# Quantization chains interleaved two by two, and halo copies cut into four groups, in a BitNet feed-forward kernel

## The chip, the cores and the metric

The kernel runs on all 8 NeuronCores of one Trainium2 chip. Every core takes one of the 8 sequences of 4096 tokens and does the same work on it; the cores exchange nothing. The metric is the device time of the slowest core in microseconds (us). Before the change the median of 3 runs is 12127.04 us (12123.81 to 12132.24).

## The reference, cut to what matters

A retention attention layer is followed by a feed-forward layer; the change touches the second alone. Cut to it:

```python
def act_quant(x):                       # one scale per token
    scale = 127.0 / clip(max(abs(x), axis=-1), 1e-05)
    return clip(round(x * scale), -128, 127) / scale

def weight_quant(w):                    # -1, 0 or 1 times one scale
    scale = 1.0 / clip(mean(abs(w)), 1e-05)
    return clip(round(w * scale), -1, 1) / scale

def ffn(x):                             # x: tokens x 1024, layer-normed
    h = act_quant(x) @ weight_quant(w1).T          # tokens x 4096
    h = conv3_over_tokens(h, conv_w) + conv_b      # each channel by itself
    h = silu(h)
    return act_quant(h) @ weight_quant(w2).T       # tokens x 1024

x = x + layernorm(attention(layernorm(x)))
x = x + layernorm(ffn(layernorm(x)))
```

The convolution has three taps, over the tokens before, at and after: at the edge of a tile of tokens it needs one column of the tile to the left and one of the tile to the right, the halo.

## The kernel before, in words

The program has three stages one behind the other: the attention layer, the quantization and transposition of the weights, and the feed-forward layer. All of the change lies in the third. It works on 16 windows (`NW`) of 256 tokens. `emit_mm1(n)` and `emit_tail(n)` write the instructions of window n into one list for each engine, and each engine runs its list in order. The lists are written in the order `emit_mm1(0)`, `emit_mm1(1)`, halo, `emit_tail(0)`, `emit_mm1(2)`, halo, `emit_tail(1)` and so on.

**`emit_mm1(n)`** loads 256 tokens (`X1T`), and for each half of 128 tokens (`jj`) normalizes them (`LN3F`), quantizes them on VectorE (`XQTM`), transposes them on TensorE and copies them back (`XQFM`). The quantization goes over two pieces of 512 columns: scale (L1020), cast to int32 (L1029), subtract (L1032), compare and add (L1037), shift and scale (L1042). Then come 32 groups (`hfc`) of 8 matmuls with 256 columns (L1081), each group evicted by ScalarE into `HT` (L1088), which holds for each of the 32 channel chunks 256 columns between two halo columns.

**The halo** between `emit_mm1(n)` and `emit_tail(n - 1)` is two VectorE copies over all 32 chunks (L1397, L1400). They wait for the last eviction of window n; the first instruction of the convolution waits for them. Before the last window a memset of the right halo (L1413) stands in their place, and waits for the output DMA of window 14.

**`emit_tail(n)`** has four parts. The convolution: for each chunk ScalarE makes the first tap (L1116), VectorE the other two (L1121, L1127), ScalarE the silu (L1134). The maximum: ScalarE takes absolute values (L1150), VectorE folds them (L1164), and a short chain turns the result into the scales (`SBCS`). The second matmul, called mm2 here: for each of 16 pairs of chunks (`pr`) VectorE runs five steps over 512 columns (L1274, L1279, L1282, L1285, L1288) that write `HQ`, and TensorE runs 8 matmuls of 512 columns on it (L1309). And the layer norm with the output DMA.

`UU`, `IA` and `HQ` have two halves of 512 columns each, and pair `pr` uses half `pr % 2`. The first step of pair `pr` therefore waits for the last matmul of pair `pr - 2`:

```python
            if pr >= 2:
                wl.append(mm_last[pr - 2])
```

`Plan.op` puts an explicit drain ahead of an instruction when it reads or writes what an instruction since the last drain wrote, or writes what one read. These drains are no rows of the trace; they show in the distance between two starts.

Of the kernel before, what the change touches and what calls it, by code (L numbers as in the profile page):

```python
# [12 lines left out]
ALU = mybir.AluOpType  # L13
# [179 lines left out]
def build_program(T=4096):  # L193
    assert T % 256 == 0
    NB = T // 128
    NW = T // 256
# [703 lines left out]
    HQ = ABQ  # L900
# [20 lines left out]
    def hmid(ht, c, a, bcol):  # L921
        return ht[:, c * 258 + a:c * 258 + bcol]

    mz_ms = None
    for c in range(32):
        mz_ms = p.op("V", lambda v, c=c: v.memset(hmid(HT0, c, 0, 1), 0.0),
                     writes=("HT0",), inc=(c == 31))

# [6 lines left out]
    m2done = {}  # L935

    def emit_mm1(n):
# [12 lines left out]
        for jj in range(2):  # L950
# [55 lines left out]
            ln3_reads = []  # L1006
            for sp_ in range(2):
                st = sp_ * 512
                lf = LN3F[:, st:st + 512]
                uu = UU[:, st:st + 512]  # L1010
                ia = IA[:, st:st + 512]
                rr = ia
                uwl = None
                if sp_ == 0:
                    uwl = [sc_ms]
                    prev_key = (n, 0) if jj == 1 else (n - 1, 1)
                    if prev_key in xq_evs:
                        uwl.append(xq_evs[prev_key])
                u_ms = p.op("V", lambda v, lf=lf, uu=uu, so=so:
                            v.tensor_scalar(  # L1020
                                uu, lf, stats[:, so + 6:so + 7], 0.5,
                                op0=ALU.mult, op1=ALU.add),
                            reads=(("LN3F", st, st + 512),
                                   ("stats", so + 6, so + 7)),
                            writes=(("UU", st, st + 512),), wait=uwl,
                            inc=(sp_ == 1))
                if sp_ == 1:
                    ln3_reads.append(u_ms)
                p.op("V", lambda v, uu=uu, ia=ia: v.tensor_copy(ia, uu),  # L1029
                     reads=(("UU", st, st + 512),),  # L1030
                     writes=(("IA", st, st + 512),))
                p.op("V", lambda v, uu=uu, ia=ia: v.tensor_tensor(  # L1032
                    uu, uu, ia, op=ALU.subtract),
                    reads=(("UU", st, st + 512), ("IA", st, st + 512)),
                    writes=(("UU", st, st + 512),))
                p.op("V", lambda v, uu=uu, ia=ia, rr=rr:
                     v.scalar_tensor_tensor(  # L1037
                         rr, uu, 0.0, ia, op0=ALU.is_ge, op1=ALU.add),
                     reads=(("UU", st, st + 512), ("IA", st, st + 512)),
                     writes=(("IA", st, st + 512),))  # L1040
                xq_ms = p.op("V", lambda v, rr=rr, st=st, so=so:
                             v.tensor_scalar(  # L1042
                                 XQTM[:, st:st + 512], rr, -1.0,
                                 stats[:, so + 7:so + 8],
                                 op0=ALU.add, op1=ALU.mult),
                             reads=(("IA", st, st + 512),
                                    ("stats", so + 7, so + 8)),
                             writes=(("XQTM", st, st + 512),),
                             inc=(sp_ == 1))
# [24 lines left out]
        for hfc in range(32):  # L1074
# [18 lines left out]
            slot_free[si] = lastev  # L1093
        mm1_ev[n] = lastev

    def emit_tail(n):
# [9 lines left out]
        add2_ms = {}  # L1106
        for c in range(32):
            s4 = c % 2
# [5 lines left out]
            if c >= 2:  # L1114
# [23 lines left out]
                wait=[a_ms], inc=True)  # L1138

# [119 lines left out]
        for pr in range(16):  # L1259
            s2 = pr % 2  # L1260
            st = s2 * 512
            uu = UU[:, st:st + 512]
            ia = IA[:, st:st + 512]
            rr = RR[:, st:st + 512]
            luu = ("UU", st, st + 512)
            lia = ("IA", st, st + 512)
            lrr = lia
            lhq = ("ABQ", st, st + 512)
            wl = [sil_ms[2 * pr + 1]]
            if pr == 0:  # L1270
                wl.append(sbc_ms)
            if pr >= 2:
                wl.append(mm_last[pr - 2])
            p.op("V", lambda v, pr=pr, uu=uu: v.tensor_tensor(  # L1274
                uu, htv[:, 2 * pr:2 * pr + 2, 1:257], SBCS[:],
                op=ALU.mult),
                reads=((htn, 2 * pr * 258, (2 * pr + 2) * 258), "RMA"),
                writes=(luu,), wait=wl)
            p.op("V", lambda v, uu=uu, ia=ia: v.tensor_scalar(  # L1279
                ia, uu, 0.5, None, op0=ALU.add),  # L1280
                reads=(luu,), writes=(lia,))
            p.op("V", lambda v, uu=uu, ia=ia: v.scalar_tensor_tensor(  # L1282
                uu, uu, 0.5, ia, op0=ALU.add, op1=ALU.subtract),
                reads=(luu, lia), writes=(luu,))
            p.op("V", lambda v, uu=uu, ia=ia, rr=rr: v.scalar_tensor_tensor(  # L1285
                rr, uu, 0.0, ia, op0=ALU.is_ge, op1=ALU.add),
                reads=(luu, lia), writes=(lia,))
            hq_ms = p.op("V", lambda v, rr=rr, st=st: v.tensor_scalar(  # L1288
                HQ[:, st:st + 512], rr, -1.0, None, op0=ALU.add),
                reads=(lrr,), writes=(lhq,), inc=True)  # L1290
            last = None
            for ci in range(2):
                c = 2 * pr + ci
                for jj2 in range(2):
                    for g_i in range(2):
                        si = m2slots[jj2 * 2 + g_i]
                        wlm = None
                        if ci == 0 and jj2 == 0 and g_i == 0:
                            wlm = [hq_ms]
                            if c == 0:  # L1300
                                if ffo_done.get(n - 1) is not None:
                                    wlm.append(ffo_done[n - 1])
                                for s_ in (3, 4, 5):
                                    if slot_free[s_] is not None:
                                        wlm.append(slot_free[s_])
                        if c == 0 and si == 2 and wlm is None:
                            wlm = [sbc_ms]
                        last = p.op("T", lambda t, si=si, c=c, jj2=jj2,
                                    g_i=g_i, st=st: t.matmul(  # L1309
                                        slot(si),  # L1310
                                        HQ[:, st + (c % 2) * 256 + jj2 * 128:
                                           st + (c % 2) * 256 +
                                           (jj2 + 1) * 128],
                                        W2T[:, c * 1024 + g_i * 512:
                                            c * 1024 + (g_i + 1) * 512],
                                        start=(c == 0), stop=(c == 31)),
                                    reads=(lhq, "WBIG"), writes=("PS",),
                                    wait=wlm,
                                    inc=(ci == 1 and jj2 == 1 and g_i == 1))
            mm_last[pr] = last  # L1320
# [68 lines left out]
    for n in range(1, NW):  # L1389
        emit_mm1(n)  # L1390
        prevHT, curHT = HTS[(n - 1) % 2], HTS[n % 2]
        pl = prevHT.rearrange("p (c e) -> p c e", e=258)
        cl = curHT.rearrange("p (c e) -> p c e", e=258)
        wl = [mm1_ev[n], mm1_ev[n - 1]]
        if n == 1:
            wl.append(mz_ms)
        p.op("V", lambda v, pl=pl, cl=cl: v.tensor_copy(  # L1397
            pl[:, :, 257:258], cl[:, :, 1:2]),
            reads=(HTnm[n % 2],), writes=(HTnm[(n - 1) % 2],), wait=wl)
        h2 = p.op("V", lambda v, pl=pl, cl=cl: v.tensor_copy(  # L1400
            cl[:, :, 0:1], pl[:, :, 256:257]),
            reads=(HTnm[(n - 1) % 2],), writes=(HTnm[n % 2],), inc=True)
        halo_ms[n - 1] = h2
        emit_tail(n - 1)

    lastHT = HTS[(NW - 1) % 2]
    ll = lastHT.rearrange("p (c e) -> p c e", e=258)
    wl = [mm1_ev[NW - 1]]
    if NW >= 2:
        wl.append(win_out_dma[NW - 2])  # L1410
    else:
        wl.append(mz_ms)
    hz = p.op("V", lambda v, ll=ll: v.memset(ll[:, :, 257:258], 0.0),  # L1413
              writes=(HTnm[(NW - 1) % 2],), wait=wl, inc=True)
    halo_ms[NW - 1] = hz
    emit_tail(NW - 1)

# [48 lines left out]
```

How the kernel before makes its waits and increments, by code:

```python
    def wait(self, eng, ms):  # L94
        if ms is None:
            return
        if isinstance(ms, MS):
            ms = [ms]
        for m in ms:
            if m is None:
                continue
            sem = self.sems[m.eng]
            val = m.val
            if m.eng in ("SPd", "Pd"):
                val = self.e[m.eng[:-1]].dma_val
            self._emit(eng, lambda obj, s=sem, v=val: obj.wait_ge(s, v))
# [86 lines left out]
def build_program(T=4096):  # L193
# [506 lines left out]
        xw = [ln2_ms]  # L700
        if b >= 1:
            xw.append(x1_dma[b - 1])
        x1_ms = p.op("V", lambda v, x1b=x1b, xb=xb: v.tensor_add(
            x1b, xb, ln2b[:]),
            reads=("xt", "ln2b"), writes=("x1t",), wait=xw, inc=True)
        blk_end_V[b] = x1_ms
        x1_dma[b] = p.dma("SP", dx1[b * 128:(b + 1) * 128, :], x1b,
                          wait=[x1_ms], sem="x1d")
    p.op("SP", lambda s, v=p.e["SP"].dma_val: s.wait_ge(sems["SPd"], v))
    p.op("P", lambda g, v=p.e["P"].dma_val: g.wait_ge(sems["Pd"], v))
    for k in ("xd0", "xd1", "td", "x1d"):
        p.op("SP", lambda sp, k=k, v=p.dsem.get(k, 0): sp.wait_ge(
# [162 lines left out]
    p.dma("SP", W1T.rearrange("p (c n) -> p c n", n=4096),
          dw1t.rearrange("(c p) n -> p c n", p=128), wait=[last_store])
    p.dma("SP", W2T.rearrange("p (c n) -> p c n", n=1024),
          dw2t.rearrange("(c p) n -> p c n", p=128))
    p.op("SP", lambda s, v=p.e["SP"].dma_val: s.wait_ge(sems["SPd"], v))
    p.op("P", lambda g, v=p.e["P"].dma_val: g.wait_ge(sems["Pd"], v))
```

## Time and profile before

| | |
|---|---|
| median of 3 runs | 12127.04 us (12123.81 to 12132.24) |
| the profiled execution's own time | 12120.38 us |
| span of its slowest core (core 5) | 12118.8 us; the 8 cores: 12102.6 to 12118.8 us |
| mean granted TensorE clock, each core | 1.00 |
| PE, busy over the span | 6701.4 us (55%) |
| DVE | 3107.4 us (26%) |
| ACT | 1564.9 us (13%) |
| feed-forward stage | begins at some 6360 us; 361 us per window |

PE is TensorE's matmuls, PEld its weight loads, DVE is VectorE, ACT ScalarE. The shares are means over stages that have different limits. A window of the third stage is a row of phases of which each has its own engine: in the window taken here as the example, mm1 is at 7628 to 7751 us, convolution at 7751 to 7820, maximum and scales to 7842, mm2 from 7842 to 7933, and output, load and normalization to the next mm1 at 7989.

### The profile page before, as it was taken

How to read it: one execution, taken by the hardware profiler on the slowest of the kernel's cores; microseconds unless marked ns; L12 is line 12 of the kernel's file. 1: busy time of each engine (PE TensorE's matmuls, PEld its weight loads, DVE VectorE, ACT ScalarE, POOL GpSimd, SP SyncE). 2: the span in 40 equal slices, each digit the busy share in tenths (PEclk: the TensorE clock that was granted, in tenths of full speed). 3: DMA queues.
4: the chain of work that ended last, by engine and by line, in shares of the span. 5: the costliest groups of instructions: out<-in, count | busy, mean ns of one | idle time of the engine just before them, and what ended most of it. 6: DMA issues, size and time to landing. Idle time of an engine off the chain costs nothing. (4 is left out here: it accounts for less than half of the span.)

```text
span 12118.8 us, 69415 instructions; the slowest of 8 cores (12102.6 to 12118.8 us)
## 1 busy us (share of the span) xinstructions
PE 6701.4 (55%) x14923; PEld 1591.2 (13%) x14923; DVE 3107.4 (26%) x5745; ACT 1564.9 (13%) x2642; POOL 264.1 (2%) x427
## 2 busy tenths in 40 slices
PE   3666666666666666664226445456445446545545
PEld 0111111111111111111001001111101111101110
DVE  1112111211111121212431332222333222333224
ACT  0010000000000000000011111211111111111121
POOL 0000000000000000000000000000000000000000
DMA  4000000000000000001540000000000000000000
GB/s 72 6 11 11 6 10 11 11 6 11 11 11 6 11 11 11 6 11 44 150 152 2 7 7 0 7 7 7 7 7 3 5 7 7 7 7 7 0 7 7
DMA packets 125284, 208.16 MB, mean 17 GB/s; under 512 B 78210, under 2 KB 78402, under 8 KB 121794
## 3 DMA queue, kind: packets, MB, share of 16 engines
q1 hardware_dynamic: 107026, 119.75, 3.1%
q0 software_dynamic: 17904, 83.96, 2.6%
q8 instruction: 189, 3.10, 0.1%
q14 instruction: 165, 1.35, 0.0%
HBM read 170.10 MB, written 50.33 MB: 18 GB/s over the span
## 5 line engine op out<-in xcount | busy, mean ns | idle before, releaser
L418 PE MATMUL PS<-WBIG,ln 128*128 128x512 bf16 x3072 | 1862.7, 606 | 298.8 <-ACT ln L395 45.9
L1081 PE MATMUL PS<-XQFM,WBIG 128*128 128x256 bf16 x4096 | 1608.3, 393 | 364.3 <-ACT XQFM L1063 22.2
L1309 PE MATMUL PS<-WBIG,ABQ 128*128 128x512 bf16 x2048 | 1242.2, 607 | 243.8 <-DVE ABQ L1288 74.6
L1181 PE MATMUL PT<-IDENT,RMB 128*128 128x128 bf16 x32 | 8.8, 275 | 1358.4 <-DVE RMB L1172 1357.1
L671 PE MATMUL PS<-WBIG,og 128*128 128x512 bf16 x1024 | 620.4, 606 | 125.7 <-ACT og L659 45.3
L1081 PEld LDWEIGHTS PS<-XQFM,WBIG 128*128 128x128 bf16 x4096 | 428.3, 105 | 1542.6 <-issue 1542.6
L547 DVE TENSOR_TENSOR Ab<-PS,MASKB 128x256 bf16<-128x256 f32 x256 | 108.8, 425 | 1773.0 <-PE PS L535 1763.5
L418 PEld LDWEIGHTS PS<-WBIG,ln 128*128 128x128 bf16 x3072 | 321.3, 105 | 1830.0 <-issue 1830.0
L1058 PE MATMUL PT<-IDENT,XQTM 128*128 128x128 bf16 x256 | 73.0, 285 | 810.5 <-DVE XQTM L1042 792.5
L1397 DVE COPY HT<-HT 128x32 bf16<-128x32 bf16 x15 | 3.6, 238 | 1906.6 <-ACT HT L1088 1906.6
L653 PE MATMUL PT<-IDENT,og 128*128 128x128 bf16 x512 | 146.0, 285 | 514.9 <-DVE og L640 475.3
L1088 ACT ACTIVATE HT<-PS 128x256 bf16<-128x256 f32 x512 | 198.4, 387 | 1763.7 <-PE PS L1081 1763.7
L390 PE MATMUL PT<-IDENT,ln 128*128 128x128 bf16 x256 | 72.6, 284 | 637.7 <-ACT ln L380 619.7
L1121 DVE SCALAR_TENSOR_TENSOR A0B<-HT,CW,A0B 128x256 f32<-128x256 bf16 x512 | 248.2, 485 | 582.4 <-ACT A0B L1116 582.4
L1309 PEld LDWEIGHTS PS<-WBIG,ABQ 128*128 128x128 bf16 x2048 | 214.3, 105 | 1268.3 <-issue 1268.3
L1274 DVE TENSOR_TENSOR UU<-HT,RMA 128x512 f32<-128x512 bf16 x256 | 177.1, 692 | 617.9 <-PE PS L1309 520.5
L854 PE MATMUL PT<-IDENT,WTERN 128*128 128x128 bf16 x512 | 146.6, 286 | 289.8 <-DVE WTERN L836 157.7
L1116 ACT ACTIVATE A0B<-HT,CB,CW 128x256 f32<-128x256 bf16 x512 | 299.7, 585 | 18.0 <-DVE HT L1400 12.3
L1134 ACT ACTIVATE HT<-A0B 128x256 bf16<-128x256 f32 x512 | 214.5, 419 | 658.7 <-DVE A0B L1127 658.7
L565 PE MATMUL PS<-vtm,Ab 128*128 128x128 bf16 x512 | 145.2, 284 | 248.5 <-DVE Ab L547 217.6
L659 ACT ACTIVATE og<-PT 128x1024 bf16<-128x1024 bf16 x64 | 65.5, 1024 | 1607.8 <-PE PT L653 1607.8
L679 DVE BATCH_NORM_STATS2 bn<-PS 128x6 f32<-128x512 f32 x32 | 22.4, 699 | 943.1 <-PE PS L671 943.1
(169 smaller groups left out, 5082.9 us busy)
## 6 DMA issues: line engine op xcount, KB each, us to landing
WSTG<-w POOLq DMA_DIRECT2D x64, 512.0 KB, 3.8
WSTG<-w POOLq DMA_DIRECT2D x16, 2048.0 KB, 9.0
xt<-x SPq DMA_DIRECT2D x32, 512.0 KB, 4.6
x1s<-x1t SPq DMA_DIRECT2D x32, 512.0 KB, 3.0
X1T<-x1s SPq DMA_DIRECT2D x16, 1024.0 KB, 4.8
y<-X1T SPq DMA_DIRECT2D x16, 1024.0 KB, 3.9
ctab<-costab SPq DMA_DIRECT2D x32, 256.0 KB, 4.5
stab<-sintab SPq DMA_DIRECT2D x32, 256.0 KB, 4.6
```

What stands on the lines that cost most here:

```text
L418: coff=coff: t.matmul(slot(si), ln1fm[:, c * 128:(c + 1) * 128], Wsrc[:, c * wmul + coff:c * wmul + coff + 512], start=(c == 0), stop=(c = ...
L565: sf=(b == 0): t.matmul(slot(osi)[:, hh * 128:(hh + 1) * 128], Ab[:, reg * 512 + hh * 128: reg * 512 + (hh + 1) * 128], vtm[:, hx * 128:(h ...
L653: tms = p.op("T", lambda t, bank=bank, hh=hh, c=c: t.transpose(bank[:, hh * 128:(hh + 1) * 128], og[:, c * 128:(c + 1) * 128], IDENT[:]), ...
L671: wms2 = p.op("T", lambda t, si=si, c=c, g_i=g_i: t.matmul(slot(si), og[:, c * 128:(c + 1) * 128], WO[:, c * 1024 + g_i * 512:c * 1024 + ( ...
L854: t.transpose(bank[:, k * 128:(k + 1) * 128], WTERN[:, c * 128:(c + 1) * 128], IDENT[:]),
L1081: mms = p.op("T", lambda t, si=si, c=c, hfc=hfc: t.matmul(slot(si)[:, 0:256], W1T[:, c * 4096 + hfc * 128:c * 4096 + (hfc + 1) * 128], XQF ...
L1088: lastev = p.op("S", lambda s, si=si, hfc=hfc, HT=HT: s.activation(hmid(HT, hfc, 1, 257), slot(si)[:, 0:256], AF.Identity), reads=("PS",), ...
L1116: t0 = p.op("S", lambda s, c=c, a0=a0, HT=HT: s.activation(a0, hmid(HT, c, 0, 256), AF.Identity, scale=CW[:, c * 3:c * 3 + 1], bias=CB[:, ...
L1121: p.op("V", lambda v, c=c, a0=a0, HT=HT: v.scalar_tensor_tensor(a0, hmid(HT, c, 1, 257), CW[:, c * 3 + 1:c * 3 + 2], a0, op0=ALU.mult, op1 ...
L1134: sil_ms[c] = p.op("S", lambda s, c=c, a0=a0, HT=HT: s.activation(hmid(HT, c, 1, 257), a0, AF.Silu), reads=(l0,), writes=((htn, c * 258 + ...
L1274: p.op("V", lambda v, pr=pr, uu=uu: v.tensor_tensor(uu, htv[:, 2 * pr:2 * pr + 2, 1:257], SBCS[:], op=ALU.mult), reads=((htn, 2 * pr * 258 ...
L1309: g_i=g_i, st=st: t.matmul(slot(si), HQ[:, st + (c % 2) * 256 + jj2 * 128: st + (c % 2) * 256 + (jj2 + 1) * 128], W2T[:, c * 1024 + g_i * 512:
```

## The change

Three things are different; what is computed is the same.

1. In `emit_mm1`, the quantization's loop is turned inside out: for each of the five steps, both pieces.
2. In `emit_tail`, the loop over 16 pairs becomes one over 8 groups (`pg`) of two pairs: for each of the five steps both pairs, then the 16 matmuls of both. Which buffer half a pair uses and what it waits for stay.
3. The two halo copies over 32 chunks become four times two copies over 8 chunks, in the convolution's loop at chunks 0, 8, 16 and 24. Each waits for the eviction of the last of its 8 chunks alone. The memset before the last window stands in the convolution's loop of that window and waits for nothing.

```diff
+        for c in range(32):
+            if c % 8 == 0:
+                g = c // 8
+                if nxtv is not None:
+                    p.op("V", lambda v, g=g, nxtv=nxtv: v.tensor_copy(
+                        htv[:, g * 8:(g + 1) * 8, 257:258],
+                        nxtv[:, g * 8:(g + 1) * 8, 1:2]),
+                        reads=(HTnm[(n + 1) % 2],), writes=(htn,),
+                        wait=[evac_ms[(n + 1, g * 8 + 7)]])
+                    hl_last = p.op("V", lambda v, g=g, nxtv=nxtv:
+                                   v.tensor_copy(
+                                       nxtv[:, g * 8:(g + 1) * 8, 0:1],
+                                       htv[:, g * 8:(g + 1) * 8, 256:257]),
+                                   reads=(htn,),
+                                   writes=(HTnm[(n + 1) % 2],),
+                                   wait=[evac_ms[(n, g * 8 + 7)]],
+                                   inc=(g == 3))
+                elif g == 0:
+                    p.op("V", lambda v: v.memset(htv[:, :, 257:258], 0.0),
+                         writes=(htn,))
...
+        if nxtv is not None:
+            halo_ms[n + 1] = hl_last
...
-        for pr in range(16):
-            s2 = pr % 2
+        for pg in range(8):
+            for step in range(5):
+                for k in range(2):
+                    pr = 2 * pg + k
+                    st = k * 512
...
+                    if step == 0:
+                        wl = [sil_ms[2 * pr + 1]]
+                        if pr == 0:
+                            wl.append(sbc_ms)
+                        if pr >= 2:
+                            wl.append(mm_last[pr - 2])
...
+            for k in range(2):
+                pr = 2 * pg + k
+                st = k * 512
...
+                            if ci == 0 and jj2 == 0 and g_i == 0:
+                                wlm = [hq_ms[pr]]
...
+                mm_last[pr] = last
```

**VectorE's order in mm2.** Before, from the first pair of a window on. HT0, HT1 are the two `HT` buffers, RMA holds the scales (`SBCS`), ABQ is `HQ`; sem_S is ScalarE's semaphore, sem_T TensorE's, the wait for `mm_last`.

```order
L1274 TENSOR_TENSOR UU<-HT0,RMA 128x512 [waits sem_S]
L1279 TENSOR_SCALAR IA<-UU 128x512
L1282 SCALAR_TENSOR_TENSOR UU<-UU,IA 128x512
L1285 SCALAR_TENSOR_TENSOR IA<-UU,IA 128x512
L1288 TENSOR_SCALAR ABQ<-IA 128x512
L1274 TENSOR_TENSOR UU<-HT0,RMA 128x512 [waits sem_S]
L1279 TENSOR_SCALAR IA<-UU 128x512
L1282 SCALAR_TENSOR_TENSOR UU<-UU,IA 128x512
L1285 SCALAR_TENSOR_TENSOR IA<-UU,IA 128x512
L1288 TENSOR_SCALAR ABQ<-IA 128x512
L1274 TENSOR_TENSOR UU<-HT0,RMA 128x512 [waits sem_S,sem_T]
```

After, at the same place (x2 is two instructions in a row, one for each pair):

```order
L1307 TENSOR_TENSOR UU<-HT0,RMA 128x512 [waits sem_S] x2
L1314 TENSOR_SCALAR IA<-UU 128x512 x2
L1319 SCALAR_TENSOR_TENSOR UU<-UU,IA 128x512 x2
L1325 SCALAR_TENSOR_TENSOR IA<-UU,IA 128x512 x2
L1331 TENSOR_SCALAR ABQ<-IA 128x512 x2
L1307 TENSOR_TENSOR UU<-HT0,RMA 128x512 [waits sem_S,sem_T] x2
```

The second pair's first step, with its wait for TensorE, has moved ahead of the first pair's other four steps. TensorE's and ScalarE's orders in the whole program are the same as before.

**VectorE's order at the turn from mm1 to the convolution.** Before, the end of the quantization of window 1 and the tail of window 0:

```order
L1037 SCALAR_TENSOR_TENSOR IA<-UU,IA 128x512
L1042 TENSOR_SCALAR XQTM<-IA,stats 128x512
L1397 COPY HT0<-HT1 128x32 [waits sem_S,sem_V]
L1400 COPY HT1<-HT0 128x32
L1121 SCALAR_TENSOR_TENSOR A0B<-HT0,CW,A0B 128x256 [waits sem_S]
```

After, from the same quantization on; the fence's last two rows stand again at chunks 8, 16 and 24:

```order
L1035 TENSOR_TENSOR UU<-UU,IA 128x512 x2
L1040 SCALAR_TENSOR_TENSOR IA<-UU,IA 128x512 x2
L1046 TENSOR_SCALAR XQTM<-IA,stats 128x512 x2
L1120 COPY HT0<-HT1 128x8 [waits sem_S]
L1126 COPY HT1<-HT0 128x8 [waits sem_S]
```

The copies are a quarter as wide, and ScalarE's first convolution instruction no longer waits for those of its own window.

## Rows read from the trace of the kernel before

**Rows 1.** Groups of instructions, whole run: busy us, mean ns, idle before, releasers.
```profile
L1081 PE MATMUL PS<-XQFM,WBIG 128*128 128x256 bf16 x4096 | 1608.3, 393 | 364.3 <-ACT XQFM L1063 22.2
L1309 PE MATMUL PS<-WBIG,ABQ 128*128 128x512 bf16 x2048 | 1242.2, 607 | 243.8 <-DVE ABQ L1288 74.6
...
L1274 DVE TENSOR_TENSOR UU<-HT,RMA 128x512 f32<-128x512 bf16 x256 | 177.1, 692 | 617.9 <-PE PS L1309 520.5 <-ACT RMA L1252 97.4
```

**Rows 2.** Busy by stretch: PE, PEld, DVE, ACT, POOL, clock, DMA (mm1, mm2).
```profile
7628.00:7751.00 123.00, 100.52 (x256) 26.77 (x256) 0.06 (x1) 12.54 (x33) 0.00 (x0) 1.00 0.00 0
7845.00:7933.00 88.00, 77.02 (x127) 13.29 (x127) 43.71 (x75) 0.00 (x0) 0.00 (x0) 1.00 0.00 0
```

**Rows 3.** Instructions in time at the start of mm2: start, duration, what, idle.
```profile
7841.60 0.69 DVE L1274 TENSOR_TENSOR UU<-HT,RMA 128x512 f32<-128x512 bf16 x1 [6.05 <-ACT RMA L1252]
7842.37 0.43 DVE L1279 TENSOR_SCALAR IA<-UU 128x512 int32<-128x512 f32 x1
7842.88 0.69 DVE L1282 SCALAR_TENSOR_TENSOR UU<-UU,IA 128x512 f32<-128x512 f32 x1
7843.65 0.69 DVE L1285 SCALAR_TENSOR_TENSOR IA<-UU,IA 128x512 int32<-128x512 f32 x1
7844.42 0.43 DVE L1288 TENSOR_SCALAR ABQ<-IA 128x512 bf16<-128x512 int32 x1
7844.76 0.69 DVE L1274 TENSOR_TENSOR UU<-HT,RMA 128x512 f32<-128x512 bf16 x1
7845.48 0.10 PEld L1309 LDWEIGHTS PS<-WBIG,ABQ 128*128 128x128 bf16 x1 [4.97 <-issue]
...
7851.01 0.69 DVE L1274 TENSOR_TENSOR UU<-HT,RMA 128x512 f32<-128x512 bf16 x1 [3.03 <-PE PS L1309]
...
7853.81 0.43 DVE L1288 TENSOR_SCALAR ABQ<-IA 128x512 bf16<-128x512 int32 x1
...
7856.52 0.10 PEld L1309 LDWEIGHTS PS<-WBIG,ABQ 128*128 128x128 bf16 x1 [0.61 <-issue]
7856.53 0.69 DVE L1274 TENSOR_TENSOR UU<-HT,RMA 128x512 f32<-128x512 bf16 x1 [2.29 <-PE PS L1309]
```

**Rows 4.** Instructions in time, quantization ahead of mm1, first half of the tokens.
```profile
7603.21 0.49 DVE L1020 TENSOR_SCALAR UU<-LN3F,stats 128x512 f32<-128x512 f32 x1 [1.34 <-POOL stats L1000]
...
7605.81 0.49 DVE L1042 TENSOR_SCALAR XQTM<-IA,stats 128x512 bf16<-128x512 int32 x1
7606.21 0.48 DVE L1020 TENSOR_SCALAR UU<-LN3F,stats 128x512 f32<-128x512 f32 x1
...
7608.82 0.49 DVE L1042 TENSOR_SCALAR XQTM<-IA,stats 128x512 bf16<-128x512 int32 x1
7609.23 0.69 DVE L954 BATCH_NORM_STATS2 bn<-X1T 128x6 f32<-128x512 f32 x1
7609.53 0.10 PEld L1058 LDWEIGHTS PT<-IDENT,XQTM 128*128 128x128 bf16 x1 [36.77 <-issue]
...
7609.83 0.68 DVE L957 BATCH_NORM_STATS2 bn<-X1T 128x6 f32<-128x512 f32 x1
```

**Rows 5.** Instructions in time, from mm1 into the convolution.
```profile
7750.38 0.39 ACT L1088 ACTIVATE HT<-PS 128x256 bf16<-128x256 f32 x1 [3.43 <-PE PS L1081]
7750.94 0.24 DVE L1397 COPY HT<-HT 128x32 bf16<-128x32 bf16 x1 [127.10 <-ACT HT L1088]
...
7751.58 0.60 ACT L1116 ACTIVATE A0B<-HT,CB,CW 128x256 f32<-128x256 bf16 x1 [0.81 <-DVE HT L1400]
...
7754.85 0.48 DVE L1121 SCALAR_TENSOR_TENSOR A0B<-HT,CW,A0B 128x256 f32<-128x256 bf16 x1 [1.15 <-ACT A0B L1116]
```

**Rows 6.** Instructions in time, before the convolution of the last window, VectorE and ScalarE.
```profile
11913.27 1.23 DVE L1371 TENSOR_TENSOR X1T<-X1T,FFO 128x1024 f32<-128x1024 f32 x1 [1.47 <-ACT FFO L1365]
11918.71 0.09 DVE L1413 MEMSET HT<- 128x32 bf16 x1 [4.22 <-DMA y<-X1T]
...
11918.89 0.60 ACT L1116 ACTIVATE A0B<-HT,CB,CW 128x256 f32<-128x256 bf16 x1 [5.72 <-DVE HT L1413]
```

More of the change, by code:

```diff
@@ L922, in hmid @@
         return ht[:, c * 258 + a:c * 258 + bcol]
[L924 to L927, printed above, removed]
     mm1_ev = {}
@@ L935, in build_program @@
     m2done = {}
+    evac_ms = {}
+    mz_ms = None
+    for c in range(32):
+        mz_ms = p.op("V", lambda v, c=c: v.memset(hmid(HT0, c, 0, 1), 0.0),
+                     writes=("HT0",), inc=(c == 31))
+    halo_ms[0] = mz_ms
     def emit_mm1(n):
@@ L1005, in emit_mm1 @@
             xq_ms = None
[L1006 to L1041, printed above, removed]
-                             v.tensor_scalar(
[L1043 to L1049, printed above, removed]
@@ new lines, in emit_mm1 @@
+            sl = lambda st: (("UU", st, st + 512), ("IA", st, st + 512))
+            for step in range(5):
+                for sp_ in range(2):
+                    st = sp_ * 512
+                    lf = LN3F[:, st:st + 512]
+                    uu = UU[:, st:st + 512]
+                    ia = IA[:, st:st + 512]
+                    if step == 0:
+                        uwl = None
+                        if sp_ == 0:
+                            uwl = [sc_ms]
+                            prev_key = (n, 0) if jj == 1 else (n - 1, 1)
+                            if prev_key in xq_evs:
+                                uwl.append(xq_evs[prev_key])
+                        p.op("V", lambda v, lf=lf, uu=uu, so=so:
+                             v.tensor_scalar(
+                                 uu, lf, stats[:, so + 6:so + 7], 0.5,
+                                 op0=ALU.mult, op1=ALU.add),
+                             reads=(("LN3F", st, st + 512),
+                                    ("stats", so + 6, so + 7)),
+                             writes=(("UU", st, st + 512),), wait=uwl)
+                    elif step == 1:
+                        p.op("V", lambda v, uu=uu, ia=ia:
+                             v.tensor_copy(ia, uu),
+                             reads=(("UU", st, st + 512),),
+                             writes=(("IA", st, st + 512),))
+                    elif step == 2:
+                        p.op("V", lambda v, uu=uu, ia=ia: v.tensor_tensor(
+                            uu, uu, ia, op=ALU.subtract),
+                            reads=sl(st), writes=(("UU", st, st + 512),))
+                    elif step == 3:
+                        p.op("V", lambda v, uu=uu, ia=ia:
+                             v.scalar_tensor_tensor(
+                                 ia, uu, 0.0, ia, op0=ALU.is_ge,
+                                 op1=ALU.add),
+                             reads=sl(st), writes=(("IA", st, st + 512),))
+                    else:
+                        xq_ms = p.op("V", lambda v, ia=ia, st=st, so=so:
+                                     v.tensor_scalar(
+                                         XQTM[:, st:st + 512], ia, -1.0,
+                                         stats[:, so + 7:so + 8],
+                                         op0=ALU.add, op1=ALU.mult),
+                                     reads=(("IA", st, st + 512),
+                                            ("stats", so + 7, so + 8)),
+                                     writes=(("XQTM", st, st + 512),),
+                                     inc=(sp_ == 1))
@@ L1093, in emit_mm1 @@
             slot_free[si] = lastev
+            evac_ms[(n, hfc)] = lastev
         mm1_ev[n] = lastev
@@ L1106, in emit_tail @@
         add2_ms = {}
+        nxtv = None
+        if n + 1 < NW:
+            nxtv = HTS[(n + 1) % 2].rearrange("p (c e) -> p c e", e=258)
+        hl_last = None
         for c in range(32):
+            if c % 8 == 0:
[17 more added lines that the diff above has]
+                         writes=(htn,))
             s4 = c % 2
@@ L1258, in emit_tail @@
         mm_last = {}
-        for pr in range(16):
-            s2 = pr % 2
[L1261 to L1320, printed above, removed]
@@ L1390, in build_program @@
         emit_mm1(n)
[L1391 to L1403, printed above, removed]
-        emit_tail(n - 1)
[L1406 to L1415, printed above, removed]
+        emit_tail(n - 1)
     emit_tail(NW - 1)
```

67 lines of the change are left out of this document (added).

## The prediction

> **What bounds the kernel now.** I read the page's shares first: PE 55%, DVE 26%, ACT 13%. They name no bound, since the feed-forward stage is a row of phases that wait for each other. So I read by phase.
>
> In mm1 and mm2 TensorE is the bound. In the stretches of one window it is busy 100.5 of 123 us and 77.0 of 88 us, and the weight loads fill most of the rest; DVE is busy in half of mm2 [rows 2]. In time, mm2 goes like this: VectorE's first step of a pair starts at 7851.01 and the next pair's at 7856.53, just when TensorE begins its next 8 matmuls (weight load at 7856.52). So eight matmuls take 5.52 us, 0.69 each, and the period is theirs. VectorE's five steps take 3.24 us (7851.01 to 7853.81 + 0.43 = 7854.24), and TensorE needs their result only at 7856.52: 2.28 us of slack for each pair [rows 3]. VectorE idles 617.9 us ahead of this step, 520.5 of it released by the matmuls [rows 1]. This overlap is all that the two halves of `HQ` buy: VectorE fills one while TensorE reads the other.
>
> Outside the matmul phases, VectorE and ScalarE set the pace, and TensorE waits: there a shorter VectorE chain is worth its whole length.
>
> The granted clock is 1.00 in mm1 and mm2 [rows 2]. Yet 256 more columns cost 607 - 393 = 214 ns [rows 1], 0.84 ns a column, which is the pace of the lower level, 1.2 GHz. So idle time that the change may put between matmuls has no faster pace to take from them.
>
> **mm2, the large term.** The wait of pair 2pg+1 is for the last matmul of pair 2pg-1. Before, it stood behind all five steps of pair 2pg. Now it stands behind step 0 of pair 2pg alone, and steps 1 to 4 of *both* pairs are queued behind it on VectorE. It is released when all 16 matmuls of the group before are done, and TensorE then has nothing: its next matmul waits for `HQ` of pair 2pg, four steps away. VectorE and TensorE, side by side before, now take turns, at 7 borders between 8 groups in each window.
>
> The gap at one border is the VectorE chain from that release to the first `HQ`. Spacings [rows 3]: with a drain between, a 0.69 us step is followed after 0.77 (7841.60 to 7842.37, 7842.88 to 7843.65) and a 0.43 us step after 0.51 (7842.37 to 7842.88). With no dependence between, the next starts before the first's recorded end: 0.43 is followed after 0.34 (7844.42 to 7844.76), and 0.69 after 0.60 (7609.23 to 7609.83 [rows 4]). So a drain costs 0.17 us. Interleaved, the drain stands only between steps:
>
> - step 0 of the second pair: 0.77
> - step 1, both: 0.34 + 0.51
> - step 2, both: 0.60 + 0.77
> - step 3, both: 0.60 + 0.77
> - step 4 of the first pair, to its end: 0.43
>
> That is 4.79 us. Then TensorE starts. Behind `XQTM` this takes 7609.53 - (7608.82 + 0.49) = 0.22 us [rows 4]; behind the first `HQ` of a window it takes 7845.48 - (7844.42 + 0.43) = 0.63 us [rows 3], but there it waits for up to five semaphores in turn. At the other borders there is one. I take 0.25. The gap is 5.04 us, with ends of 5.01 and 5.42. VectorE starts when TensorE's next weight load would (0.01 us apart [rows 3]), so the whole gap is added: 7 x 16 x 5.04 = **+564.5 us** (561 to 607).
>
> At the start of a window's mm2 the first `HQ` took 7844.42 + 0.43 - 7841.60 = 3.25 us [rows 3]. Now step 0 of the first pair (0.60) and the 4.79 stand before it, 5.39: 16 x 2.14 = **+34.2 us**. The second pair is ready 0.4 us behind the first, 5 us early.
>
> The saved drains in mm2 (8 become 4 in two pairs) are in this sum; they shorten a chain which before cost nothing, because TensorE's 5.52 us hid it.
>
> **The quantization ahead of mm1.** Here TensorE idles until `XQTM` (36.77 us since its last weight load [rows 4]), and the second half of the tokens stands behind the first half's copy on ScalarE, so both halves are on the path. Before: 7603.21 to 7608.82 + 0.49, 6.10 us. Interleaved, by the same spacings (0.49 gives 0.40 without a drain, 7605.81 to 7606.21, and 0.48 + 0.08 with one): 0.40 + 0.56 + 0.34 + 0.51 + 0.60 + 0.77 + 0.60 + 0.77 + 0.40 + 0.49 = 5.44. It saves 0.66 in 32 halves: **-21.1 us**. If the drains saved nothing it would be 0.
>
> **The halo.** ScalarE's list holds all 32 evictions of the window ahead of the convolution, so an earlier copy of the first 8 chunks does not start the convolution during mm1. What goes is the 0.81 us in which ScalarE waits for the two copies [rows 5], 15 times: **-12.2 us**. The new copies at chunks 8, 16 and 24 run in the 1.15 us in which VectorE waits for ScalarE [rows 5]. A copy of 32 columns takes 0.24 us; two narrower ones with drains of 0.08 ahead take 0.64 at most, so I cost them at nothing. Uncovered they would cost 3 x 15 x 0.64 = 29 us. Their semaphores have passed long before. The first group's copies run during mm1, where VectorE waits anyway.
>
> In the last window ScalarE no longer waits 5.72 us for memset and output DMA [rows 6]. VectorE is then late next: the memset can follow at 11914.50 and not at 11918.71, 4.2 us earlier, and the first tap can be done by then. I take **-5 us**, between 4.2 and 5.7.
>
> **Sum.** 564.5 + 34.2 - 21.1 - 12.2 - 5 = +560.4 us. The profiled execution took 12120.4 us, so 12680.8; it lies 6.7 us below the median of the runs shown, by which it would be 12687.4. I predict **12684 us**.
>
> **Rivals.**
>
> *An independent instruction waits too.* The four spacings without a drain come from two short places. If in the interleaved chain each instruction waited until the one ahead was done, every spacing would be 0.77 or 0.51: the gap 0.77 + 2 x 0.51 + 4 x 0.77 + 0.43 = 5.30, and with 0.25 it is 5.55; 112 x 5.55 = 622. The start costs 0.77 + 5.30 - 3.25 = 2.82, times 16 = 45; the quantization saves nothing. 622 + 45 - 17 = +650, **12774**. Against it: the 0.34, 0.40 and 0.60 in rows 3 and 4. The Trainium skill would side with this rival (VectorE: DVE Perf Modes, The DRAIN you can't avoid): behind every instruction the pipe is flushed, and "the next op does not start until the 8-stage pipe empties". The start at 7844.76, 0.09 us ahead of the recorded end of the one before [rows 3], speaks against it here.
>
> *The restart is slow at every border.* If TensorE needs 0.63 us and not 0.25 after each gap: 112 x 0.38 = +43, **12727**. For it: the one restart behind `HQ` in rows 3. Against it: the 0.22 behind `XQTM` with its two semaphores.
>
> *The copies of the halo delay the convolution.* +29, **12713**. Against it the 1.15 us hole.
>
> *Not slower: the overlap stays.* The place is the wait of pair 2pg+1, and the mechanism is that it is released early enough for VectorE to run the chain beside the group's last 8 matmuls. TensorE would then have no gap: 34 - 21 - 12 - 5 = -4, **12119**, no change. The point from which it decides: the gap would have to be under (4 + 24) / 112 = 0.25 us for the time to stay within 0.2% (24 us). For it speaks only that VectorE has 2.28 us to spare in each pair. Against it: the wait is for the last matmul of the pair that used the second half, which is the last of the group, and in rows 3 the same wait is released just at the end of its 8 matmuls. A faster TensorE would not turn the sign either: if the columns of mm2 all went at the upper level, that would give 2048 x 0.21 = 438 us, less than 560, and no row shows the upper level.
>
> **How the numbers follow.** Forecast 78%, by itself 12660 to 12715 from the ends of restart, memset and drain. Independent instructions wait 8%; slow restart 8%; halo copies delay 3%; overlap stays 2%; something that no row shows 1%. The range 12645 to 12775 takes in all but the last two, and below the forecast allows for 0.3 us less at each border. About 0.2% is what a measurement of this kernel can tell from no change. All cases but the overlap lie over 4% above: slower 97%, same 2%, faster 1%.
>
> **What would show it.** Right: ahead of the `HQ` matmuls, idle time of TensorE released by `HQ` of about 7 x 16 x 5 us and more, in place of 74.6 us [rows 1]; mm2 at about 16 x 0.69 us busy and 5 us idle in turn, 126 us and not 88 in a window; the first `HQ` 5.4 us behind its start; windows 396 us apart, where they were 361; no wait of ScalarE for a halo copy; the spacing 0.34 between the two step-1 instructions. Wrong: a gap at the borders under 4.8 or over 5.5 us, matmuls in mm2 that are not 0.69 us apart, or a longer convolution.

## The result

The changed kernel takes 12686.97 us (median of 8 runs, 12685.03 to 12692.92); the kernel before, run beside it, 12126.68 us (8 runs, 12123.14 to 12133.08). The ratio is 1.0462 (95% interval 1.0450 to 1.0473): 560.3 us slower. Forecast were 12684 us and, as the sum of the terms, +560.4.

The two agree better than they deserve. The profiled executions can be cut at the first instruction of the feed-forward stage (the first batch-norm statistics). Before, that stage runs from 6362.5 to 12118.8 us, 5756.3 us; after, from 6380.2 to 12688.7, 6308.5 us. So the stage is 552.2 us longer. The rest lies in the two stages ahead, in which nothing is changed; over the ten profiles of this study the slowest core enters the third stage at 6362.5 to 6387.1 us. The stage's own length is therefore the sharper measure: within one profile the 8 cores enter the third stage up to some 24 us apart, and yet its length differs by 4 us at most between them (5755.2 to 5756.9 us before, 6308.1 to 6310.5 after; means 5756.2 and 6309.4). The experiments are read by it too. The slowest core's value can lie some 1.2 us from the mean of the 8 cores.

### The profile page after: what moved, and what is told of

It is laid out like the page before. It is cut to its first block and busy times, and to the rows that moved or that the text cites. A ratio compares the mean times of both kernels' runs of the same rounds, so it can differ in the third digit from the quotient of the medians.

```text
span 12688.7 us, 69042 instructions; the slowest of 8 cores (12665.8 to 12688.7 us)
## 1 busy us (share of the span) xinstructions
PE 6701.5 (53%) x14923; PEld 1590.9 (13%) x14923; DVE 3063.5 (24%) x5835; ACT 1563.0 (12%) x2642; POOL 264.7 (2%) x427
## 5 line engine op out<-in xcount | busy, mean ns | idle before, releaser
L1358 PE MATMUL PS<-WBIG,ABQ 128*128 128x512 bf16 x2048 | 1242.1, 607 | 837.4 <-DVE ABQ L1331 680.1
L1149 DVE SCALAR_TENSOR_TENSOR A0B<-HT,CW,A0B 128x256 f32<-128x256 bf16 x512 | 248.2, 485 | 1919.1 <-ACT A0B L1144 1919.0
L1307 DVE TENSOR_TENSOR UU<-HT,RMA 128x512 f32<-128x512 bf16 x256 | 176.0, 693 | 1249.4 <-PE PS L1358 1151.9
L1387 ACT ACTIVATE FFO<-PS,stats 128x512 f32<-128x512 f32 x64 | 40.5, 684 | 2095.0 <-PE PS L1358 2071.7
L1155 DVE SCALAR_TENSOR_TENSOR A0B<-HT,CW,A0B 128x256 f32<-128x256 bf16 x512 | 247.9, 484 | 40.2 <-issue 2.1
```

Source lines behind the costliest of these rows:

```text
L1149: p.op("V", lambda v, c=c, a0=a0, HT=HT: v.scalar_tensor_tensor(a0, hmid(HT, c, 1, 257), CW[:, c * 3 + 1:c * 3 + 2], a0, op0=ALU.mult, op1 ...
L1155: v.scalar_tensor_tensor(a0, hmid(HT, c, 2, 258), CW[:, c * 3 + 2:c * 3 + 3], a0, op0=ALU.mult, op1=ALU.add),
L1307: p.op("V", lambda v, pr=pr, uu=uu: v.tensor_tensor(uu, htv[:, 2 * pr:2 * pr + 2, 1:257], SBCS[:], op=ALU.mult), reads=((htn, 2 * pr * 258 ...
L1358: g_i=g_i, st=st: t.matmul(slot(si), HQ[:, st + (c % 2) * 256 + jj2 * 128: st + (c % 2) * 256 + (jj2 + 1) * 128], W2T[:, c * 1024 + g_i * 512:
```

## The profile after

The groups of instructions over the whole run, of the changed kernel (busy us, mean ns, idle before, releasers):

```profile
L1085 PE MATMUL PS<-XQFM,WBIG 128*128 128x256 bf16 x4096 | 1608.6, 393 | 364.0 <-ACT XQFM L1067 22.2
L1358 PE MATMUL PS<-WBIG,ABQ 128*128 128x512 bf16 x2048 | 1242.1, 607 | 837.4 <-DVE ABQ L1331 680.1
L1144 ACT ACTIVATE A0B<-HT,CB,CW 128x256 f32<-128x256 bf16 x512 | 299.5, 585 | 0.0
...
L1307 DVE TENSOR_TENSOR UU<-HT,RMA 128x512 f32<-128x512 bf16 x256 | 176.0, 693 | 1249.4 <-PE PS L1358 1151.9 <-ACT RMA L1283 97.5
```

TensorE does the same work in the same 607 ns a matmul as in [rows 1], but its idle time ahead of the mm2 matmuls has gone from 243.8 to 837.4 us, and what ends it is `HQ` (ABQ) from VectorE, where that had been 74.6 us. That is +593.6 us in one row. VectorE's idle time ahead of the first step has doubled too, from 617.9 to 1249.4 us: both engines wait, each for the other. ScalarE's wait ahead of the first tap, which was there before [rows 5, 6], is 0.0.

Now the start of mm2 in time (start, duration, engine, line; x2 is two instructions in a row):

```profile
7960.03 1.29 DVE L1307 TENSOR_TENSOR UU<-HT,RMA 128x512 f32<-128x512 bf16 x2 [6.06 <-ACT RMA L1283]
7961.40 0.76 DVE L1314 TENSOR_SCALAR IA<-UU 128x512 int32<-128x512 f32 x2
7962.25 1.29 DVE L1319 SCALAR_TENSOR_TENSOR UU<-UU,IA 128x512 f32<-128x512 f32 x2
7963.61 1.29 DVE L1325 SCALAR_TENSOR_TENSOR IA<-UU,IA 128x512 int32<-128x512 f32 x2
7964.98 0.76 DVE L1331 TENSOR_SCALAR ABQ<-IA 128x512 bf16<-128x512 int32 x2
...
7966.05 10.93 PE L1358 MATMUL PS<-WBIG,ABQ 128*128 128x512 bf16 x16 [6.81 <-DVE ABQ L1331]
...
7971.92 0.69 DVE L1307 TENSOR_TENSOR UU<-HT,RMA 128x512 f32<-128x512 bf16 x1 [6.18 <-PE PS L1358]
...
7977.09 0.69 DVE L1307 TENSOR_TENSOR UU<-HT,RMA 128x512 f32<-128x512 bf16 x1 [4.48 <-PE PS L1358]
7977.86 0.76 DVE L1314 TENSOR_SCALAR IA<-UU 128x512 int32<-128x512 f32 x2
7978.70 1.29 DVE L1319 SCALAR_TENSOR_TENSOR UU<-UU,IA 128x512 f32<-128x512 f32 x2
7980.06 1.29 DVE L1325 SCALAR_TENSOR_TENSOR IA<-UU,IA 128x512 int32<-128x512 f32 x2
7981.44 0.76 DVE L1331 TENSOR_SCALAR ABQ<-IA 128x512 bf16<-128x512 int32 x2
7982.07 0.10 PEld L1358 LDWEIGHTS PS<-WBIG,ABQ 128*128 128x128 bf16 x1 [5.60 <-issue]
7982.08 10.93 PE L1358 MATMUL PS<-WBIG,ABQ 128*128 128x512 bf16 x16 [5.09 <-DVE ABQ L1331]
```

The reader is to see the turn-taking. The first step of the group's first pair runs at 7971.92, half-way through TensorE's 16 matmuls. The second pair's (7977.09) comes when they are over, and the rest of the chain behind it, with TensorE idle for 5.09 us. Groups start 16.03 us apart (7966.05, 7982.08): 16 x 0.69 = 11.04, and 4.99 added. In [rows 3] two pairs took 2 x 5.52. Over the whole run, all 112 borders look like this one: the group's first weight load comes a median of 5.70 us behind the start of the last matmul before it, where within a group it comes after some 0.68. The matmuls of one window's mm2 take 123.1 us in place of 88.2, and windows follow each other at 395.3 us in place of 360.5 (medians).

The turn from mm1 to the convolution, and the quantization ahead of mm1, in the same view:

```profile
8119.04 0.88 DVE L1023 TENSOR_SCALAR UU<-LN3F,stats 128x512 f32<-128x512 f32 x2 [1.34 <-POOL stats L1002]
8120.00 0.76 DVE L1031 CAST IA<-UU 128x512 int32<-128x512 f32 x2
...
8123.57 0.88 DVE L1046 TENSOR_SCALAR XQTM<-IA,stats 128x512 bf16<-128x512 int32 x2
...
8264.88 0.39 ACT L1092 ACTIVATE HT<-PS 128x256 bf16<-128x256 f32 x1 [3.43 <-PE PS L1085]
8265.16 0.59 ACT L1144 ACTIVATE A0B<-HT,CB,CW 128x256 f32<-128x256 bf16 x1
```

The chain of ten steps takes 8119.04 to 8123.57 + 0.88, 5.41 us, where it was 6.10 [rows 4]. ScalarE goes from the last eviction to the first tap without a wait, where it waited 0.81 us [rows 5]. The copies later in the convolution's loop:

```profile
12270.20 0.48 DVE L1155 SCALAR_TENSOR_TENSOR A0B<-HT,CW,A0B 128x256 f32<-128x256 bf16 x1
12270.77 0.18 DVE L1120 COPY HT<-HT 128x8 bf16<-128x8 bf16 x1
12271.03 0.19 DVE L1126 COPY HT<-HT 128x8 bf16<-128x8 bf16 x1
12271.82 0.48 DVE L1149 SCALAR_TENSOR_TENSOR A0B<-HT,CW,A0B 128x256 f32<-128x256 bf16 x1 [0.60 <-ACT A0B L1144]
12272.38 0.48 DVE L1155 SCALAR_TENSOR_TENSOR A0B<-HT,CW,A0B 128x256 f32<-128x256 bf16 x1
```

VectorE still waits 0.60 us for ScalarE behind them, and the chunk takes the usual 2.18 us (12270.20 to 12272.38). They are covered. In the last window, where nothing is copied, the convolution is 1.2 us longer than before (71.3 us and not 70.1): its first tap comes early, but VectorE has still to finish the layer norm of the window ahead.

## The experiments

Eight kernels in two groups, each group timed beside the kernel before on its own chip: the medians of the kernel before are 12133.1 us for the two kernels with an mm2 loop alone or undone, the moved wait and the moved drains, and 12126.4 us for the other four. "Stage" is the length of the feed-forward stage in the profile, against 5756.3 us before and 6308.5 in the changed kernel; "idle" is TensorE's idle time ahead of the mm2 matmuls, in the same profile. The 5756.3 is from the one profile of the kernel before, so the differences of the stage are not all taken on one chip, as those of the medians are.

| kernel | median us | ratio (95% interval) | stage us | idle us |
|---|---|---|---|---|
| the changed kernel | 12686.97 | 1.0462 (1.0450 to 1.0473) | +552.2 | 837.4 |
| mm2 interleaved, nothing else | 12736.56 | 1.0497 (1.0483 to 1.0511) | +595.1 | 838.5 |
| changed kernel, mm2 loop of before | 12092.09 | 0.9966 (0.9953 to 0.9978) | -39.5 | 243.8 |
| quantization interleaved, nothing else | 12114.17 | 0.9989 (0.9981 to 0.9998) | -21.2 | 243.8 |
| halo in four groups, nothing else | 12109.71 | 0.9986 (0.9978 to 0.9995) | -19.5 | 245.7 |
| changed kernel, wait at the fifth step | 12133.58 | 0.9999 (0.9990 to 1.0008) | -6.3 | 277.9 |
| changed kernel, drains moved | 12681.35 | 1.0452 (1.0438 to 1.0467) | +543.4 | 849.6 |
| changed kernel, drains doubled | 12778.08 | 1.0539 (1.0523 to 1.0555) | +650.9 | 907.6 |
| mm2 loop of before, convolution pipelined | 11587.91 | 0.9556 (0.9543 to 0.9569) | -538.8 | 243.8 |

Two rows need care. With the drains moved, 48 of the 2048 matmul records of mm2 are missing from the trace (x2000), and each hole of 0.61 us counts as idle: some 29 of the 849.6 us. And for the two small edits the medians moved by less than the stage, -12.2 and -16.6 us, though their intervals hold both values (about -23 to -2 and -27 to -6 us).

**The mm2 loop alone.** The kernel before with the loop over `pg`, `step` and `k` of the change, and nothing else:

```diff
-        for pr in range(16):
+        for pg in range(8):
+            for step in range(5):
+                for k in range(2):
```

> The kernel before with the interleaved mm2 loop alone; quantization ahead of mm1 and halo as before. Theory (VectorE and TensorE take turns at 7 borders in each of 16 windows): 12127 + 564.5 + 34.2, some 12725 us, and with the gap of 4.99 us that the trace of the changed kernel shows 12720. TensorE's idle time ahead of the mm2 matmuls 837 us, as in the changed kernel. Rival (part of the 560 us comes from the other two edits): clearly below 12687.

Measured: 4.97% slower, 603.4 us in the median and +595.1 us in the stage, where the sum of the two mm2 terms was +598.7. The idle time ahead of the mm2 matmuls is that of the changed kernel to 1.1 us:

```profile
L1327 PE MATMUL PS<-WBIG,ABQ 128*128 128x512 bf16 x2048 | 1242.0, 606 | 838.5 <-DVE ABQ L1300 681.2
```

The whole loss is this edit's.

**The mm2 loop undone.** The reverse:

```diff
-        for pg in range(8):
-            for step in range(5):
-                for k in range(2):
+        for pr in range(16):
```

> The changed kernel with the mm2 loop of before: the interleaved quantization and the four halo groups alone. Theory: -21 us and -17 us, 12088 us, 0.3% below before; feed-forward windows 358.3 us apart where they were 360.4. Rival (the two small edits are hidden, or are lost in other waits): 12127.

Measured: 0.34% faster than before, stage -39.5 us. The other two edits are gains, and neither was lost in another wait. 595.1 - 39.5 = 555.6, against 552.2 for all three together: the parts add up to within 3.4 us.

**The wait moved.** The fifth step is the only one that writes what the matmuls read, `HQ`; `UU` and `IA` are VectorE's own. Order and buffers stay as in the changed kernel:

```diff
                     if step == 0:
...
-                        if pr >= 2:
-                            wl.append(mm_last[pr - 2])
...
                         hq_ms[pr] = p.op("V", lambda v, ia=ia, st=st:
...
                                          reads=(lia,), writes=(lhq,),
+                                         wait=([mm_last[pr - 2]]
+                                               if pr >= 2 else None),
                                          inc=True)
```

> The changed kernel with the same interleaving, buffers and order, but the wait for the matmuls of pair pr-2 moved from the first of the five steps to the fifth, the only one that writes what they read. Theory (the place of the wait makes the loss, not the interleaving): VectorE has the first four steps done before TensorE is through, no gaps at the borders, idle time ahead of the mm2 matmuls 75 + 34 = 110 us of VectorE's making; 12127 + 34 - 38 = 12123 us. Rival (the interleaved chain itself, two pairs before the first HQ, is too long): gaps stay, near 12687.

Measured: 0.9999, no difference from before (+0.4 us in the median; forecast -4), and -6.3 us in the stage, with 34 us lost at the windows' starts and 39.5 gained by the other two edits. The groups of instructions:

```profile
L1358 PE MATMUL PS<-WBIG,ABQ 128*128 128x512 bf16 x2048 | 1242.2, 607 | 277.9 <-DVE ABQ L1329 108.7
```

And VectorE at the third group of a window, in time:

```profile
7882.47 1.29 DVE L1323 SCALAR_TENSOR_TENSOR IA<-UU,IA 128x512 int32<-128x512 f32 x2
7884.13 0.43 DVE L1329 TENSOR_SCALAR ABQ<-IA 128x512 bf16<-128x512 int32 x1 [0.37 <-PE PS L1358]
7889.60 0.43 DVE L1329 TENSOR_SCALAR ABQ<-IA 128x512 bf16<-128x512 int32 x1 [5.04 <-PE PS L1358]
```

VectorE has done the first four steps of both pairs 0.37 us before the first half of `HQ` comes free. That half is filled at 7884.13, 5.5 us before TensorE is through with the other (7889.60), and so TensorE goes on without a gap. The gaps at the 112 borders are gone: 559.5 of the 593.6 us. What is left is 277.9 - 243.8 = 34.1 us, the later first `HQ` of each window, forecast as 34.2. Interleaving by itself costs that; the loss comes from *where the wait stands* in the interleaved order. This is the experiment that tells the forecast's mechanism from a chain that is simply too long.

**Drains, moved.** An explicit drain between the two instructions of each step, in mm2 and in the quantization:

```diff
                 for k in range(2):
+                    if k == 1:
+                        p.drain("V")
```

> The changed kernel with an explicit drain between the two instructions of each interleaved step, in mm2 and in the quantization. Theory (a drain costs 0.17 us, and only those between release and first HQ count in mm2): 3 x 0.17 x 112 = 57, 4 x 0.17 x 16 = 11, 5 x 0.17 x 32 = 27, together +95: 12782 us; gap at a border 5.5 us. Rival (an independent instruction waits for the one ahead anyway, so the drains change nothing): 12687.

Measured: 12681.35 us, no slower than the changed kernel. The number is near the rival's 12687, but it speaks for neither side, because the kernel did not have the drains that the expectation counted. A drain between the two clears the record by which `Plan.op` sets its own; between the steps no drain was left. The drains had moved, not doubled. The matmuls of mm2 show what that does:

```profile
7983.48 10.93 PE L1362 MATMUL PS<-WBIG,ABQ 128*128 128x512 bf16 x16 [4.93 <-DVE ABQ L1335]
7999.34 10.93 PE L1362 MATMUL PS<-WBIG,ABQ 128*128 128x512 bf16 x16 [4.93 <-DVE ABQ L1335]
```

Groups are 15.86 us apart and not 16.03. On the chain from release to the first `HQ` there are three drains (inside steps 1 to 3) and no longer four (between steps 0 and 4): one less, 0.17 us less. By itself this is -19 us in 112 borders, and the quantization has five drains in place of four (5.58 us and not 5.41 in each half), +5. That makes -13.4; the stage is 8.8 us shorter. The runs do not account for the other 4.6 us.

**Drains, doubled.** The same, with a drain ahead of every instruction of the chains but the first:

```diff
+                    if step or k:
+                        p.drain("V")
```

> The changed kernel with a drain ahead of every instruction of the interleaved chains, where x7 had only moved them: there the drains between the steps had gone, since the drain between the two instructions had cleared what they were for. Theory (0.17 us for each drain, wherever it stands): gap at a border 5.51 us, +58; start +11; quantization +27; together +96, 12783 us. Rival (a drain costs nothing, an independent instruction waits for the one ahead anyway): 12687.

Measured: 12778.08 us; the stage 98.7 us longer than in the changed kernel (6407.2 against 6308.5), forecast 96. The idle time ahead of the mm2 matmuls grew by 70.2 us, forecast 58 + 11.

```profile
7991.87 10.94 PE L1362 MATMUL PS<-WBIG,ABQ 128*128 128x512 bf16 x16 [5.59 <-DVE ABQ L1335]
8008.40 10.94 PE L1362 MATMUL PS<-WBIG,ABQ 128*128 128x512 bf16 x16 [5.59 <-DVE ABQ L1335]
```

Groups 16.53 us apart, 0.50 more for three drains; the quantization takes 6.24 us and not 5.41, 0.83 more for five. This kernel also is the first rival made real: with every instruction held until the one ahead is done, the time is 12778, where the rival said 12774. The changed kernel lies 91 us below it, so there an instruction that depends on nothing is not held like this.

**The quantization alone.** Only the loop over `step` and `sp_` in `emit_mm1`:

```diff
-            for sp_ in range(2):
-                st = sp_ * 512
+            for step in range(5):
+                for sp_ in range(2):
+                    st = sp_ * 512
```

> The kernel before with the interleaved quantization ahead of mm1 alone. Theory (four drains less in each of 32 halves, all of them on the path): 0.66 to 0.69 x 32, -21 to -22 us against before; the five steps in 5.44 us. Rival (a later wait takes the gain): 0.

Measured: 0.9989 and stage -21.2 us (mean of the 8 cores -21.4); the five steps take 5.41 us, forecast 5.44. The gain is not lost in a later wait.

**The halo alone.** Only the copies in the convolution's loop, `halo_ms[0] = mz_ms`, and the memset of the last window:

```diff
         for c in range(32):
+            if c % 8 == 0:
+                g = c // 8
...
-        h2 = p.op("V", lambda v, pl=pl, cl=cl: v.tensor_copy(
-            cl[:, :, 0:1], pl[:, :, 256:257]),
```

> The kernel before with the halo copies in four groups alone. Theory: ScalarE no longer waits 0.81 us in 15 windows and 5.7 us once, -12 and -5, some -17 us against before. Rival (the copies in the convolution's loop delay it): 3 x 15 x 0.64 = 29 us of cost, so +12.

Measured: 0.9986 and stage -19.5 us, with 0.0 us of ScalarE's wait left. On this core the stage is shorter than on the other seven; the mean of the 8 cores is -18.1.

**Interleaving where nothing covers the chain.** The convolution has the same form as mm2's chain, but TensorE is idle beside it. ScalarE's list was tap(c), silu(c), tap(c+1); silu(c) waits for VectorE, and tap(c+1), which waits for nothing of chunk c, stands behind it. In this kernel, which has the mm2 loop of before, tap(c+1) goes first:

```diff
+            if c == 0:
+                t0s = {0: emit_t0(0)}
+            if c + 1 < 32:
+                t0s[c + 1] = emit_t0(c + 1)
...
-                writes=(l0,), wait=[t0])
+                writes=(l0,), wait=[t0s[c]])
```

> The changed kernel with the mm2 loop of before, and with ScalarE's first tap of chunk c+1 issued ahead of the silu of chunk c. It interleaves where nothing covers the chain: before, a chunk takes 2.18 us in which TensorE is idle, ScalarE busy 1.00 and VectorE 0.97. Theory (a chain is worth interleaving where it is on the path): a chunk takes about 1.15 us, 32 x 16 x 1.0 = -510 us against the 12092 us of x2, some 11580. Rival (the path is as long as before, because VectorE's or ScalarE's drains and waits in turn hold it): near 12092.

Measured: 11587.91 us, 4.4% faster than before and the fastest kernel here. The convolution, in time (VectorE and ScalarE):

```profile
7654.13 0.48 DVE L1159 SCALAR_TENSOR_TENSOR A0B<-HT,CW,A0B 128x256 f32<-128x256 bf16 x1 [0.39 <-ACT A0B L1126]
7654.42 0.60 ACT L1126 ACTIVATE A0B<-HT,CB,CW 128x256 f32<-128x256 bf16 x1
7654.69 0.48 DVE L1165 SCALAR_TENSOR_TENSOR A0B<-HT,CW,A0B 128x256 f32<-128x256 bf16 x1
7655.12 0.48 DVE L1159 SCALAR_TENSOR_TENSOR A0B<-HT,CW,A0B 128x256 f32<-128x256 bf16 x1
7655.27 0.42 ACT L1172 ACTIVATE HT<-A0B 128x256 bf16<-128x256 f32 x1 [0.25 <-DVE A0B L1165]
...
7656.47 0.48 DVE L1159 SCALAR_TENSOR_TENSOR A0B<-HT,CW,A0B 128x256 f32<-128x256 bf16 x1 [0.30 <-ACT A0B L1126]
```

Two chunks take 7654.13 to 7656.47, 2.34 us, where one took 2.18; the stage is 499.3 us shorter than in the changed kernel with the mm2 loop of before (5217.5 against 5716.8), forecast 510. So 4.1 of the 4.4% are this edit's, and the rest is the quantization's and the halo's.

## Why the prediction was right, point by point

**The place of the wait.** The step on which all rested was that the second pair's wait for TensorE now stands ahead of the whole chain. The time rows after show it, the mm2 loop alone brings the whole loss, and moving the wait to the fifth step takes it away with everything else left as it is. Shown.

**The gap at a border.** Forecast 5.04 us, measured 4.99. The idle time of TensorE grew by 593.6 us, forecast 564.5 + 34.2 = 598.7. Most of the five us are in the restart, taken as 0.25 us: behind `HQ` it takes 7982.07 - (7981.44 + 0.42) = 0.21 us at a border, which is 112 x 0.04 = 4.5 us. The chain from release to the first `HQ` takes 4.77 us (7977.09 to 7981.86), forecast 4.79. At a window's start the restart takes 7966.05 - (7964.98 + 0.42) = 0.65 us. So the rival that put a slow restart at every border is out. That it is slow at a window's start because several semaphores are waited for there, as the prediction has it, fits, but no run changes their number: not shown.

**The late first `HQ`.** Forecast 34.2 us, measured 34.1 in the kernel with the wait moved.

**The quantization.** Forecast -21.1, measured -21.2.

**The halo.** Forecast -12.2 and -5, measured -19.5 together on the slowest core, 2.3 us more, and -18.1 in the mean of the 8 cores, 0.9 more. The term that was mis-sized is the 0.81 us: the first tap now starts at 8265.16, 0.11 us ahead of the recorded end of the eviction (8264.88 + 0.39 = 8265.27), as independent instructions do, while I had it start at the end. 15 x 0.11 = 1.7 us. The last window gave back 5.7 us of wait and the same 0.1, less the 1.2 us by which its convolution is longer, some 4.6 us: VectorE was late next, as forecast.

**The independent instructions.** The rival by which each waits for the one ahead was priced at 12774 us; the kernel with all the drains took 12778, and the changed one 12687. In the changed kernel an instruction that reads nothing fresh begins 0.09 us ahead of the recorded end of the one before: two of 0.69 us take 1.29, and two of 0.42 take 0.76. Shown for this kernel's 512-column forms. The prediction quotes half of what the Trainium skill (VectorE: DVE Perf Modes, The DRAIN you can't avoid) says on this: the same paragraph goes on that "A next op that is not held starts earlier". With that sentence the section does not side with the rival, and the 0.09 us here agree with it.

**The total.** Stage +552.2, where the terms said +560.4; of the difference 5 us are the gaps and 1 to 2 the halo, and the rest is within what the stage differs between cores. That the medians differ by 560.3 owes some 8 us to the stages ahead of the change. The runs do not say why these stages take more time in one profile than in another: the slowest cores enter the third stage over a span of 25 us, with and without the change. This is left open. So the mechanism and the terms were right, and the agreement to 0.1 us is luck: two differences of some 8 us cancel. One sign of the prediction was 3 us too high, the 126 us of mm2 in a window: the matmuls take 88 + 7 x 5.04 = 123 us, as measured (123.1), and with the late first `HQ` it is 125.

## What to carry to other kernels

Interleaving two chains on one engine moves every wait of the second chain ahead of the rest of the first. Before doing it, look at which wait that is: one for the engine that is the bound turns overlap into turns, and here cost 4.99 us at each of 112 places to save 0.17 us per drain in a chain that had 2.28 us of slack. Put a wait at the first instruction that really needs it (here the fifth step and not the first), and spend the reordering on stretches in which nothing else covers the chain: there it was worth 499 us in the convolution, 4.1%, and 21 us in the quantization.

## What the runs showed of the hardware

- An explicit drain on VectorE costs 0.17 us in these chains at every place that was tried: 0.50 us more at a border for three of them, 0.17 less for one fewer, 0.83 more in the quantization for five.
- One thing of the program and not of the chip: a drain put in by hand can silently cancel those that `Plan.op` would put in. Adding drains between the instructions of a step removed those between the steps, and the kernel with "more drains" was no slower.
- TensorE's weight load starts 0.21 us behind the recorded end of `HQ` at a border, and 0.65 us behind it at a window's start, where several waits stand ahead of it. Whether their number is the reason is not shown.
- TensorE's pace did not change: 607 ns for a matmul with 512 columns, beside 5 us of idle time at every border as without it, at a granted clock of 1.00 in all profiles. The starts tell the same: 0.687 us apart with 512 columns and 0.474 with 256, 0.83 ns a column. This is the pace of the lower level, 1.2 GHz, though the profile lists a granted clock of 1.00; the pace is what the time follows, and nothing here tells what such gaps would cost at the upper one.
